# Reordering the ten pairs of layer 1, and two gathers with them

## What was changed

Layer 1 takes its ten pairs in another order: still four P, three D and three W, but one W now stands first. The weights follow the order. The ten gathers of a tile stay ten; in layer 1 seven stood behind the last P (pair 6), and now one stands behind the P of pair 3, one behind that of pair 5 and five behind that of pair 7. Layer 2 is untouched.

```diff
-KINDS = {1: "PDPDPDPWWW", 2: "WPDPWPDPDP"}
-GATHERS_BEHIND = {1: {6: 7}, 2: {1: 1, 3: 1, 5: 1}}
+KINDS = {1: "WPDPDPDPWW", 2: "WPDPWPDPDP"}
+GATHERS_BEHIND = {1: {3: 1, 5: 1, 7: 5}, 2: {1: 1, 3: 1, 5: 1}}
```

## The computation

```python
e = stack([tbl_f[ids[:, f]] for f in range(39)], axis=1)      # (1024, 39, 16)
x0 = xk = e
for idx, (W, b) in enumerate(params):                         # three layers of 128
    z = einsum('bhd,bkd,hks->bsd', x0, xk, W) + b[None, :, None]
    z = relu(z)
    if idx != 2:
        xk = z[:, :64, :]
        direct.append(z[:, 64:, :])
    else:
        direct.append(z)
h = concatenate([sum(concatenate(direct, 1), -1), dense_ctx], 1)
y = relu(relu(h @ W_top1 + b_top1) @ W_top2 + b_top2) @ W_top3
```

## Where the time went without the edit

| | before |
|---|---|
| median of 3 runs | 1267.77 us |
| profiled execution, its own time | 1266.16 us |
| its span | 1264.3 us |
| TensorE (PE) busy | 1213.5 us, 96% |
| VectorE (DVE) busy | 1123.1 us, 89% |
| GpSimd (POOL) busy | 994.8 us, 79% |
| ScalarE (ACT) busy | 679.7 us, 54% |
| mean granted TensorE clock | 0.992 |

### Its profile

How to read it: one execution, slowest core, us unless ns; L and a number is a source line. 1 busy time by engine, 2 the same in 40 slices (tenths; PEclk the granted TensorE clock), 3 DMA queues, 4 the chain that set the end, 5 groups by cost and what they waited for, 6 DMA issues and landing times.

```text
span 1264.3 us, 12570 instructions
## 1 busy us (share of the span) xinstructions
PE 1213.5 (96%) x4164; PEld 777.7 (62%) x4164; DVE 1123.1 (89%) x974; ACT 679.7 (54%) x782; POOL 994.8 (79%) x612
## 2 busy tenths in 40 slices
PE   3899999999999999999999999999999999999997
PEld 1466666666656666666666666666665666666665
DVE  2589999999988999999997999999998899999973
ACT  2365555556644556555555555555654456655543
POOL 6688888888876988888886888888886698885552
PEclk9899999999999999999999999999999999999998
DMA  7977766676665775776666576667665577677310
GB/s 224 341 290 287 263 230 236 249 285 240 230 224 176 279 279 200 271 273 238 231 232 237 215 259 229 239 250 284 241 231 218 178 282 264 220 267 266 116 59 1
DMA packets 82322, 295.03 MB, mean 233 GB/s; under 512 B 11583, under 2 KB 21567, under 8 KB 56528
## 3 DMA queue, kind: packets, MB, share of 16 engines
q1 hardware_dynamic: 72016, 291.58, 61.9%
q0 software_dynamic: 10240, 2.64, 2.2%
HBM read 291.55 MB, written 52.24 MB: 272 GB/s over the span
## 4 chain that ended last, share of the span: by engine, by line
PE 61%; DVE 21%; issue 7%; ACT 4%; DMA 3%; POOL 2%; DVEq 0%; SPq 0%; ACTq 0%; POOLq 0%
PE z_ps L390 22%; PE z_ps L373 14%; DVE kept L524 11%; PE z_ps L410 8%; PE z_ps L397 8%; PE z_ps L398 7%; DVE low L534 6%; DVE passing_ps L524 4%; ACT high L627 4%; DMA x_rows<-x0c 2%; POOL gathered L332 2%; PE spare_ps L440 1%; PE spare_ps L430 1%; PE spare_ps L431 1%; DMA x0t<-x0t 1%
## 5 line engine op out<-in xcount | busy, mean ns | idle before, releaser
L343 POOL TENSOR_TENSOR low<-kept,high 128x1024 fp32r<-128x1024 f32 x288 | 688.9, 2409 | 172.0 <-ACT high L627 138.1
L524 DVE TENSOR_TENSOR kept<-x_rows,z_ps 128x1024 f32<-128x1024 f32 x448 | 532.9, 1213 | 56.0 <-ACT z_ps L630 53.0
L397 PE MATMUL z_ps<-high,w_high 128*128 128x512 f32 x960 | 406.1, 423 | 22.7 <-ACT high L627 21.5
L627 ACT ACTIVATE high<-kept 128x1024 fp32r<-128x1024 f32 x288 | 305.4, 1060 | 226.6 <-DVE kept L524 217.9
L398 PE MATMUL z_ps<-high,w_low 128*128 128x512 f32 x960 | 379.5, 395 | 0.0
L332 POOL DMA_INDIRECT gathered<-in_table,index_sb x320 | 305.7, 955 | 83.4 <-issue 67.7
L410 PE MATMUL z_ps<-low,w_high 128*128 128x512 f32 x960 | 349.4, 446 | 0.0
L390 PE MATMUL z_ps<-kept,w_whole 128*128 128x512 f32 x640 | 301.4, 593 | 2.8 <-DVE kept L524 2.8
L534 DVE TENSOR_TENSOR low<-passing_ps,high 128x1024 fp32r<-128x1024 f32 x192 | 234.3, 1220 | 27.9 <-ACT high L627 16.5
L397 PEld LDWEIGHTS z_ps<-high,w_high 128*128 128x128 f32 x960 | 181.6, 189 | 112.4 <-ACT high L627 57.1
L410 PEld LDWEIGHTS z_ps<-low,w_high 128*128 128x128 f32 x960 | 181.0, 189 | 90.9 <-issue 61.2
(11 more groups left out here) (24 smaller groups left out, 167.6 us busy)
## 6 DMA issues: line engine op xcount, KB each, us to landing
x_rows<-x0c SPq DMA_DIRECT2D x160, 1024.0 KB, 5.2
right_sb<-x0t SPq DMA_DIRECT2D x31, 1792.0 KB
x0c<-x0t SPq DMA_DIRECT2D x64, 640.0 KB, 9.3
left_sb<-x0t SPq DMA_DIRECT2D x96, 80.0 KB
x0t<-x0t SPq DMA_DIRECT2D x32, 234.0 KB, 3.0
gathered<-in_table,index_sb POOLq DMA_INDIRECT x320
x0t<-gathered SPq DMA_DIRECT2D x32, 80.0 KB, 2.9
kept<-in_w_split SPq DMA_DIRECT2D x1, 1024.0 KB, 9.9
```

The lines of the kernel that those rows point to most:

```text
L343: nc.gpsimd.tensor_tensor(low_of(k, la, j), product_of(k, la, j), high_of(k, la, j).bitcast(f32), ALU.subtract).then_inc(s_low_gpsimd[la], 1)
L397: nc.tensor.matmul(z, w_high[la][:, 2 * i + n, :], moving, start=(j == 0 and n == 0), stop=False)
L524: nc.vector.tensor_tensor(product_of(k, la, j), rows, xk, ALU.mult).then_inc(s_prod[la], 1)
L627: nc.scalar.activation(high_of(k, la, j), product_of(k, la, j), ACT.Copy).then_inc(s_high[la], 1)
```

## Forecast, written ahead of the run

TensorE was taken to set the pace of an inner tile except in layer 1, where the chain runs on VectorE; 0.7 us saved times 31 inner periods, about 22 us, turns 1267.8 into 1246 us, range 1238 to 1260.

## Timing with the edit

The edit saved 1.4% of the run time.

The changed kernel takes 1248.02 us (median of 4 runs, 1247.64 to 1251.24), against 1267.42 us for the kernel before in runs of the same chip. The ratio is 0.9858, with a 95% interval of 0.9845 to 0.9871. That is 19.4 us less.

The account below looks back on a forecast made before the run.

Parts of the forecast that it names:

- a W gives TensorE more to do than VectorE: In layer 1, a W put ahead brings 1.72 us of TensorE work for one 1.13 us product, a 0.6 us lead.
- the start of layer 1 would lose its wait: Where layer 1 begins, the W ahead covers TensorE's first wait; net gain about 0.7 of the 1.0 us per tile.
- the whole loss of 1.0 us: Per inner tile, a 36.28 us period against about 35.3 us of TensorE work; the difference is lost where layer 1 begins.
- about 0.3 us of waiting would be left at the last P: At position 7 of layer 1, the last P's product still follows two D low parts, leaving some 0.3 us of waiting.
- VectorE and GpSimd have room: Before layer 2 VectorE idles 1.18 us, GpSimd 2.12; a 0.7 us shorter period fits, and gathers use GpSimd's 0.67 us gap.
- strongest way to a slower kernel: At layer 1's end, GpSimd's late low parts cost TensorE about 0.4 us net per tile, giving 1280 us; slower 0.08.

## Afterwards

### Why the prediction was right, and where it was off

The prediction was 1246 us with a range of 1238 to 1260, and 1248.02 us was measured. It had most of the wait in the wrong place, and one size was off.

**The cause.** In layer 1 TensorE waited for VectorE's run of products and low parts. The change puts one W pair ahead of the last split pair: 1.72 us of TensorE work for one vector operation of 1.13 us, so the wait shrinks by 1.72 less 1.13, or 0.59 us per tile. At the places read from the trace TensorE lost 0.99 us per tile before and loses 0.44 after; the period from layer 0 to layer 0 went from 36.28 to 35.66 us, or 0.62 us less. In the two profiled executions, 18.5 us apart, the 29 periods from the third tile on give 17.5 us; the time up to there grew by 1.4 us and the time behind the last period shrank by 2.4. What makes these two was not looked into, so it is in part luck that 0.62 times 31 inner periods, 19.2 us, comes so near to the measured 19.4. With the new order alone, and all seven gathers left behind the last low part, the kernel took 1247.42 us, so the order is the whole of the gain.

**That a W gives TensorE more to do than VectorE: right.** In the trace a W pair has four matmul records in 1.72 us, and each of a split pair's six matmuls takes 0.23 us. The Trainium skill, "FP8 and Floating Point Precision", section "TensorE Precision Notes", says that true FP32 goes through the array in four passes. By the trace the two fp32 products of a W take 1.72 over 0.46, or 3.7 times two split matmuls, which agrees roughly.

**That the start of layer 1 would lose its wait: right for the first pair, wrong in the place of most of the loss.** The prediction placed the whole loss of 1.0 us where layer 1 begins, and that place was wrong for most of it. TensorE's first pair of layer 1 starts at 641.11 in the trace of before, and only 0.28 us of the 0.99 lies there; 0.52 lies at the last split pair, where the delay of the whole run has gathered. The rounding at 648.95, which the prediction named, is that of the last split pair. So it isn't the skipped rounding at the start that pays: with the W moved to position 4 and a split pair first, the kernel took 1243.27 us, less still, with 0.27 us of wait at the first pair.

**That about 0.3 us of waiting would be left at the last P: the mechanism was right, its size was off.** It is 0.44 us at the last split pair, a P. The prediction gives no working for its 0.3. Of the 0.44, TensorE's delay up to that pair is 0.33 us, and 0.11 comes behind it: the matmul after the first one starts 0.34 us later and not 0.23. So 0.62 us per tile was gained and not 0.7; over 31 periods the missing 0.08 is about the 2 us between 1246 and 1248. With two W first this wait disappeared (period 35.37 us, 1241.24 us); 0.13 us came up elsewhere, where ScalarE waited 1.34 us to take the result of the tile before, ahead of a rounding whose product was there.

**That VectorE and GpSimd have room: right.** VectorE's idle time before layer 2 fell from 1.18 to 0.56 us. The prediction's strongest way to a slower kernel was that GpSimd's last low part of layer 1 would come too late for TensorE. It ended at 647.44 (645.05 and 2.39), and TensorE contracts it in the last 0.46 us before layer 0 begins at 650.74, so it was there 2.8 us ahead.

**What set the start of VectorE's run was not in the prediction.** At its last low part of layer 2 VectorE waited 0.40 us for a low buffer that TensorE still read, and ran without a gap from there to TensorE's wait in layer 1. With a fifth low buffer and the old order the kernel took 1251.53 us against 1267.09: much of the same gain without moving a pair. In its trace the 0.28 us at the first pair of layer 1 is gone, and 0.45 us is left at the last split pair. The changed kernel still has this wait of 0.40 us. Five buffers together with the new order were not tried.

### What to carry to other kernels

Where two engines are both near full (here 35.2 us of TensorE and 34.7 us of VectorE per tile of some 36 us), the order of unequal pieces decides what is lost: put the pieces that are long for the engine that waits and short for the one that feeds it ahead of the place where the wait gathers, and count every piece up to there, low parts too. Follow the feeding engine back from the wait to its last own wait; taking that away can pay too: here it was 0.57 us per tile against 0.62 by the new order. After each step look for the next engine whose fixed order has become the limit, as ScalarE's did here with two W first.

### What the runs showed of the hardware

A wait of TensorE costs more than its idle time. Where a split pair had to wait for its rounding, the matmul behind its first one started 0.31 to 0.35 us later and not 0.23, at four places of a tile in the kernel before and at one in the kernel after. At two of these places, pairs 4 and 5 of layer 1 before, TensorE has no idle time at all and the first matmul started on pace; only its weight load was late. Elsewhere in the split pairs a weight load starts about 0.23 us ahead of its matmul, and there it started at most 0.03 us ahead (at pair 4 the load at 646.67, its matmul at 646.70, the next matmul at 647.01). So the recorded idle of 0.17 us at the last split pair of the kernel after was 0.44 us of lost time: 0.17, the 0.16 by which the record ahead of it runs over (0.62 recorded for 0.46), and 0.11 for the late second matmul. On VectorE, too, a recorded idle of 0.40 us was 0.47 us of lost pace, since its operations are recorded as 1.21 us and start every 1.13. The Trainium skill, "Perfetto Trace Analysis", section "Per-instruction lifecycle: what the profiler-reported window actually captures", says that a vector operation's recorded time ends with the acknowledgement of its write; a record that reaches 0.08 us into the next one fits that.
